# Graph network kernel: odd region loads and key loads moved to ScalarE's queue

## The diff under test

In `region_sums` the loads of even blocks stay on SyncE. The loads of blocks 1 and 3 are begun by ScalarE at its start, and from block 3 on ScalarE begins the load of block b+2 after the two copies of odd block b. The conditions of a load are unchanged. In `source_rows` SyncE keeps only the stores. ScalarE begins the first three key loads, and later the key load of block b+3 after the high part of the first half of block b.

```diff
+            def load(e, b):
+                if b >= R:
+                    e.wait_ge(mm, b - R + 1)
+                    e.wait_ge(kd, b - R + 1)
+                e.dma_start(ring_f[b % R], region_rows[b * CAP:(b + 1) * CAP, :].rearrange("(p t) w -> p (t w)", p=P)
+                            ).then_inc(ld[b % R], 16)
...
                 @block.sync
                 @cleared(0)
                 @gate
                 def _(e):
-                    for b in range(NB):
-                        if b >= R:
-                            e.wait_ge(mm, b - R + 1)
-                            e.wait_ge(kd, b - R + 1)
-                        e.dma_start(ring_f[b % R], region_rows[b * CAP:(b + 1) * CAP, :].rearrange("(p t) w -> p (t w)", p=P)
-                                    ).then_inc(ld[b % R], 16)
+                    for b in range(0, NB, 2):
+                        load(e, b)
...
                 @block.scalar
                 @gate
                 def _(e):
+                    for b in range(1, R, 2):
+                        load(e, b)
                     for b in range(NB):
...
                         e.copy(ew_k[:, to], ring_t[b % R][:, :, RW // 2 - 1]).then_inc(kd, 1)
+                        if b % 2 and b + R - 2 < NB and b > 1:
+                            load(e, b + R - 2)
...
# source_rows
-                    for b in range(KB):
-                        load(b)
                     for b in range(NB):
-                        if b + KB < NB:
-                            load(b + KB)
                         e.wait_ge(lw, 2 * b + 2)
...
+                    def load(b):
+                        if b >= KB:
+                            e.wait_ge(oh, 2 * (b - KB) + 2)
+                        e.dma_start(key_bc[b % KB], key_rows[b * CAPT:(b + 1) * CAPT, :].rearrange("(o t) p -> o (t p)", o=1)
+                                    .broadcast_to([P, CAP])).then_inc(ld[b % KB], 16)
...
+                    for b in range(KB):
+                        load(b)
                     for n in range(NU):
                         high_part(n)
+                        if n % 2 == 0 and n // 2 + KB < NB:
+                            load(n // 2 + KB)
```

## What the kernel has to compute

```python
# layer 0                                    # layer 1
Wxh = x @ Wl.T + bl                          msg = x[src] * edge_weight[:, None]
h = silu(rbf @ Wf1.T + bf1)                  agg = segment_sum(msg, dst, N)
msg = (h @ Wf2.T + bf2) * Wxh[j]             h = relu((agg + x) @ W1 + b1)
agg = segment_sum(msg, i, N)                 out = h @ W2 + b2
out = layernorm(x + agg) * gamma + beta
# each layer is followed by x = layernorm(x + out)
```

## Baseline

| | us |
|---|---|
| median of 3 runs | 4376.06 (4370.93 to 4389.36) |
| the profiled execution | 4385.58, span 4383.3 |
| VectorE busy | 2786.4 (64%) |
| TensorE busy | 2376.8 (54%) |
| GpSimd busy | 2299.2 (52%) |
| ScalarE busy | 931.2 (21%) |
| hardware DMA queue of both stages | 384.38 MB, 28.7% of 16 engines' span |

### Its profile

One profiled execution on the slowest core, in us unless ns is written; L12 is line 12 of the kernel. 1 busy time (PEld: TensorE's weight loads), 2 busy tenths in 40 slices (PEclk: granted clock), 3 DMA queues, 4 the chain that ended last, 5 costly groups with the idle time before them and its releaser, 6 DMA issues. The chain is left out here.

```text
span 4383.3 us, 63572 instructions
## 1 busy us (share of the span) xinstructions
PE 2376.8 (54%) x20588; PEld 1887.3 (43%) x20589; DVE 2786.4 (64%) x5154; ACT 931.2 (21%) x1879; POOL 2299.2 (52%) x2228
## 2 busy tenths in 40 slices
PE   4455554555555555555555555554475066666775
PEld 3334433344334443343334444343365055555774
DVE  5555555555555555555555555555566899997776
ACT  2111111111111111111111111111011355551002
POOL 0355555555565555555566555565211655554452
PEclk9766666666666666666666666666699555557998
DMA  9422222222222222222222222221587099998993
GB/s 260 92 70 69 70 67 67 68 70 66 66 72 70 70 68 69 70 70 68 68 71 71 71 70 70 68 71 55 203 325 286 30 304 305 306 304 348 406 413 112
DMA packets 249377, 600.59 MB, mean 137 GB/s; under 512 B 100744, under 2 KB 117904, under 8 KB 236688
## 3 DMA queue, kind: packets, MB, share of 16 engines
q1 hardware_dynamic: 177488, 384.38, 28.7%
q0 software_dynamic: 68336, 213.37, 13.3%
q10 hardware_dynamic: 3408, 0.92, 0.1%
HBM read 399.44 MB, written 199.25 MB: 137 GB/s over the span
## 5 line engine op out<-in xcount | busy, mean ns | idle before, releaser
L1087 POOL DMA_INDIRECT region_rows<-x_space,pos x1664 | 1717.2, 1032 | 1231.2 <-DVE x_space L1033 738.8
L903 PE MATMUL ps_th<-in_t,w_wf 128*128 128x512 f32 x416 | 355.3, 951 | 923.0 <-ACT in_t L849 684.0
L1016 DVE TENSOR_TENSOR f_s<-ps_fx,w_bf 128x512 f32<-128x512 f32 x208 | 143.3, 689 | 1042.3 <-remote 1042.3
L903 PEld LDWEIGHTS ps_th<-in_t,w_wf 128*128 128x128 f32 x416 | 98.4, 292 | 957.3 <-ACT in_t L849 688.4
L849 ACT COPY in_t<-ps_th 128x512 f32<-128x512 f32 x208 | 121.8, 586 | 1545.6 <-remote 1280.6
L932 PE MATMUL ps_fx<-w_wf,hid_t 128*128 128x128 f32 x1664 | 366.8, 370 | 76.6 <-issue 73.3
L932 PEld LDWEIGHTS ps_fx<-w_wf,hid_t 128*128 128x128 f32 x1664 | 333.3, 285 | 88.9 <-issue 87.0
L914 PEld LDWEIGHTS ps_agg<-x_space,onehot 128*98 128x98 bf16 x1664 | 327.6, 274 | 33.1 <-issue 20.1
L1003 DVE TENSOR_REDUCE rank<-masked 128x8 f32<-128x784 f32 x208 | 326.6, 1570 | 21.5
L911 PE MATMUL ps_rank<-onehot,tri 128*128 128x392 bf16 x416 | 143.3, 436 | 353.6 <-DVE onehot L968 302.0
L914 PE MATMUL ps_agg<-x_space,onehot 128*98 128x2 bf16 x1664 | 298.2, 301 | 0.0
(11 more groups left out here) (243 smaller groups left out, 4675.0 us busy)
## 6 DMA issues: line engine op xcount, KB each, us to landing
tmp_space<-region_rows SPq DMA_DIRECT2D x98, 882.0 KB, 6.6
run_rows<-agg SPq DMA_DIRECT2D x98, 873.0 KB
x_space<-key_rows SPq DMA_DIRECT2D x98, 576.0 KB
x_space<-rbf SPq DMA_DIRECT2D x208, 256.0 KB
rel_bc<-rel_rows SPq DMA_DIRECT2D x208, 256.0 KB
region_rows<-x_space,pos POOLq DMA_INDIRECT x1664
region_rows<-x_space SPq DMA_DIRECT2D x1, 14259.0 KB, 74.8
x_space<-part_rows SPq DMA_DIRECT2D x208, 48.0 KB
```

The lines of the kernel that those rows point to most:

```text
L903: e.matmul(ps_h[:, :], wts["wf1"][:, :], in_t[:, :], start=True, stop=True).then_inc(h1, 1)
L1087: e.indirect_dma_start(out=region_rows, out_offset=bass.IndirectOffsetOnAxis(ap=pos[j][:, t:t + 1], axis=0), in_=rows_f[j][:, t, :], in_of ...
```

## A guess before measuring

Loads alone were taken to bound the region sums, VectorE the source rows. Some 70 steady blocks at 0.5 us more cost 35 us, less about 3 at the start, key loads zero: 4408 us, range 4374 to 4445.

## Timing with the edit

The edit cost 1.1% of the run time.

| | before | after |
|---|---|---|
| median of 10 runs, us | 4382.71 (4367.63 to 4418.01) | 4442.06 (4407.59 to 4457.05) |
| ratio, 95% interval | | 1.0112 (1.0073 to 1.0151) |
| profiled execution, us | 4385.58, span 4383.3 | 4365.84, span 4363.7 |

The change makes the kernel slower by about 1.1%. The ratio is that of the means of all ten runs on each side; the medians differ by 59 us. Eight of the changed kernel's ten runs are more than 1.5% longer than its profiled execution, at the same granted clock of TensorE (0.678 to 0.687 against 0.682). The profiled execution is faster than the timed runs most likely for a reason outside the change: the scatter stage ahead of the region sums, whose code is the same, ended at 3005.5 us in it and at 3079.0 us in the profile of before. No timed run has a trace that would show it. All that follows therefore counts from the last scatter on.

A forecast was written before the change was run, and what follows sets the result against it.

The forecast's parts named there:

- The step that carried it: Region sums: only loads set the pace; ScalarE issues load b+2 behind block b's copies, so at most one odd load in flight.
- an even load goes out some 4.7 us after an odd one: Region sums: even buffer freed about 4.7 us after an odd load went out; its 2.14 us transfer overlaps the next odd one.
- The pair of blocks: Region sums, steady blocks: estimated 5.9 us per pair with the change, 0.5 us more per block than now.
- The two copies: Region sums, ScalarE: an odd block's two copies add 0.39 us to the load, the second starting at 3104.86 and lasting 0.22.
- the chain: Region sums: odd load 4.5 us plus copies 0.39 us, at least 4.9 us per two blocks; sharing delays the odd by 1 us.
- The delay by sharing: Region sums: an even load's transfer overlaps the next odd one by about half on the DMA engines, delaying the odd by 1 us.
- a load on an idle queue: Region sums: a load takes 4.5 us from issue (3100.20) to first copy (3104.70) on an idle queue.
- 0.5 over 70: Region sums: 0.5 us more per block over some 70 steady blocks (3200 to 3370 us), 35 us in all.
- The start: Start of the region sums: about 3 us gained, since ScalarE need not wait for SyncE's clearing.
- Moving the key loads: Source rows: moving key loads off the store queue touches nothing on the path; effect zero, within 5 us.
- The other side: Region sums: two queues hide each other's latency, blocks land 2.14 us apart, 0.3 us saved on 70 blocks, 4355 us; faster 0.08.

## Looking back

### Why the prediction was right

**The main cause.** The change slows the kernel by 1.1% because it begins each odd region load only after the previous odd block has landed and its copies are queued. At most one odd load is then under way, and two blocks take as long as one odd load: 6.17 us from issue to copy and 0.06 us to the next issue, 6.26 us for two blocks where it was 5.08 before (142.1 us for the 56 steady blocks, 40 to 96). Even and odd together, 1.96 loads were under way on average where it was 2.62. With the loads alone split over two queues and the key loads left where they were, these 56 blocks took 172.6 us and the kernel stood at a ratio of 1.0104 (1.0064 to 1.0145) to the kernel before. With the same two queues but the odd load begun 1.56 us ahead of that copy, they took 142.8 us, with 2.60 loads under way, and the ratio was 1.0015 (0.9976 to 1.0054). So the late issue is needed for the loss in the steady blocks, and the second queue by itself does not cause it. Over the whole rest of the program, from the last scatter to the end, early issue on two queues was still 14.0 us longer than before, against 55.6 with late issue; 10.6 of the 14.0 lie at the start and in the first 40 blocks.

**The step that carried it held.** The prediction said that the region sums wait for loads alone, that ScalarE would issue an odd load only behind the copies of the odd block before, and that an even load would then share the DMA engines with it and delay it. All three are in the trace: in the kernel before every copy waits for a load while the DMA engines are 0.97 busy, a share that fell to 0.83; the odd issue stands 0.06 us behind the copy; and the 13 of 29 odd loads with on average more than one even load beside them took 6.88 us, the others 5.59. That an even load goes out some 4.7 us after an odd one, from which the delay was worked out, held for about half: of 27 even loads in the steady part, 14 went out 4.6 to 6.5 us after the last odd one and 13 only 0.04 to 2.06 us after it.

**Its terms were off, partly against each other.** The pair of blocks was put at 5.9 us and took 6.26. The two copies were counted into the chain with 0.39 us; the issue does not wait for them to end, so that term is 0.06. The delay by sharing was put at 1.0 us; 6.17 against some 4.5 for a load on an idle queue (issue to first copy before) makes 1.7. Per block that is 0.59 us more than before over 56 steady blocks (33.2 us), where 0.5 over 70 had been forecast (35). That the two sums came so near each other is in part luck. What the chain left out is that an even block, landed early, now waits for ScalarE to copy the odd one ahead of it: 1.36 us on average, 0.02 before.

**Two terms were missed.** The first 40 blocks, in which VectorE also works out counts and lists, lost 14.8 us (143.2 against 128.4); the prediction had no term for most of them. The start, forecast as a gain of 3 us, became a loss of 3.6: ScalarE does begin earlier, but with blocks 1 and 3. Block 0, which is needed first, goes out behind them and took 7.8 us to land, where it took 4.5 before. Thus 53.9 us were lost from the last scatter to the end where 32 were forecast. That is 22 of the 34 us by which the time of 4442 us lies above the forecast of 4408; 7 more come from the kernel before, whose median was 4382.71 in ten runs and 4376.06 in the three from which the forecast started. The rest no trace shows.

**Moving the key loads changes nothing that can be made out,** as forecast: in the source rows VectorE is busy 50.00 of 50 us before and after, and the stage takes 485.7 us against 485.4.

**The other side did not come.** That two queues would hide each other's fixed latency, so that blocks land 2.14 us apart, is refuted even where issue was early: 56 blocks took 142.8 us on two queues and 142.1 on one, 2.5 us per block. The Trainium skill, page "DMA: Bandwidth & Descriptors", section "Issuing engines are not separate DMA queues", states that loads begun by different engines run on the same 16 DMA engines and interleave, and that only issue time is saved. In the steady blocks the runs agree: 356 GB/s on two queues with early issue, 351 on one.

**What stays open.** Late issue put on one queue cost 17.4 us over those 56 blocks, late issue and a second queue together 30.5. Two things in the traces fit this difference. An odd load took 5.27 us from issue to copy on one queue and 6.08 on two, and an even block waited 0.02 us for its copy on one queue and 1.29 on two. What each is worth was not isolated: in the run on one queue even loads were also held behind the waiting odd ones, and in the changed kernel TensorE's granted clock was 0.88 on average from 3220 to 3270 us (1.00 before, from 3250 to 3300), between its levels of 1.2 and 2.4 GHz, which would free even buffers later. No run removed the clock's part. Nor is it settled which part of the first 40 blocks' loss comes from the second queue: with early issue they still lost 6.9 us, but there ScalarE's loads, waiting for their buffers, held up seven copies, for 50.7 us of waiting that the changed kernel does not have. The lengths of stages are from one profile of each kernel.

### What to carry to other kernels

When a load is moved to the queue of an engine that also computes, look at what that engine waits for just before it: the load inherits those waits, and if one of them is the landing of the load before, the ring is shorter than its buffers say. Begin the load at the moment when its buffer comes free, behind an instruction that waits for nothing later than that. Look at the other direction too: a load that waits for its buffer holds up the engine's own work behind it. With the DMA engines already 0.97 busy, a second queue had next to nothing to give here (356 GB/s against 351), and the first loads should go out in the order in which they are needed.

### What was unexpected in the hardware

ScalarE began the next odd load 0.06 us after the start of the first copy and ahead of the second one (copy at 3241.57, issue at 3241.63, second copy at 3241.73), although both copies stand before it in the program. The Trainium skill, page "Perfetto Trace Analysis", section "DVE / Act Engine Instruction (TENSOR_ADD, Activation, etc)", has the sequencer free for the next instruction once the last one is pushed to its wait queue; the trace agrees.

At the start of the changed kernel the copies began in pairs, although the loads did not land so. The lines are its timeline, and then the DMA issues of block 1 and of block 0 with the us to landing; on one queue the same four copies began at 3104.70, 3106.84, 3109.01 and 3111.13.

```profile
3024.36 1.49 ACTq L1141 DMA_DIRECT2D tmp_space<-region_rows  x2
...
3026.90 13.03 SPq L1141 DMA_DIRECT2D tmp_space<-region_rows  x3
3034.78 0.26 ACT L1160 COPY edges_space<-tmp_space 128x36 bf16<-128x36 bf16 x1 [7.62 <-DMA tmp_space<-region_rows]
...
3035.06 0.25 ACT L1160 COPY edges_space<-tmp_space 128x36 bf16<-128x36 bf16 x1
...
3036.88 0.26 ACT L1160 COPY edges_space<-tmp_space 128x36 bf16<-128x36 bf16 x1 [1.44 <-DMA tmp_space<-region_rows]
...
3037.17 0.25 ACT L1160 COPY edges_space<-tmp_space 128x36 bf16<-128x36 bf16 x1
...
tmp_space<-region_rows ACTq DMA_DIRECT2D x1, 882.0 KB, 4.5
...
tmp_space<-region_rows SPq DMA_DIRECT2D x1, 882.0 KB, 7.8
```

Block 1 went out first, at 3024.36, and landed 4.5 us later; block 0 went out at 3026.90 and took 7.8 us. ScalarE copies in the order of the blocks, so block 1 lay for 6 us until block 0 was there. All four copies began within 2.4 us of each other, but the first came 10.4 us after the first issue instead of 4.5.

The scatter stage ahead of the region sums, the same code in all five kernels, ended at 3005.5, 3023.0, 3055.9, 3079.0 and 3098.7 us in their profiles: it moves by up to 93 us from one execution to the next, more than the change under study.
